# Moving Mamba's first gate projections into the last expert pairs, and narrowing the wait of the last gather

### Which function is being tuned?

```python
x = x + 0.5 * ffn(layernorm(x))       # 8 experts, top 2, hidden 512, relu
x = x + attn(layernorm(x))            # mamba2(rmsnorm(.)) + ., then a silu-gated MLP
x = x + 0.5 * ffn(layernorm(x))

def mamba2(u, ...):
    zxbcdt = einsum('bld,ed->ble', u, in_proj_w)   # z (gate, 256), xBC (512), dt (4)
    xBC = silu(causal_conv4(xBC) + conv_b)
    dt = softplus(dt + dt_bias)
    y = ssd(x * dt, -exp(A_log) * dt, B, C, 64) + D * x
    return einsum('ble,de->bld', rmsnorm(y * silu(z), w), out_proj_w)
```

### What does the change do?

In the last gather, the wait on VectorE's additions asks, for the second layer, for the additions up to the end of the first group (call 3) and no longer up to the end of the middle one (call 4). In call 2, VectorE's norm of quad 0 comes after pair 24 of 28, the transposes of quad 0 ahead of the down projection of pair 26, and the four gate projections ahead of that of pair 27, with ScalarE's parts to match; step -1 no longer does them.

```diff
@@ gather_last, GpSimd
-                    pool.wait_ge(combined, BEGIN[c] + TILES * (c // GROUPS))
+                    pool.wait_ge(combined, BEGIN[c] if c < GROUPS else BEGIN[c - 1] + TILES)
@@ experts, ScalarE
                     exps(c, j)
+                    if c == GROUPS - 1 and u == TR - 2:
+                        un_T(0, 0)
+                    if c == GROUPS - 1 and u == TR - 1:
+                        for i in range(QT):
+                            sz(0, 0, i)
@@ step, ScalarE
-                if ahead:
+                if ahead and n > 0:
                     un_T(n, v)
...
-                if n in Z_FIRST:
+                if n in Z_FIRST and n > 0:
                     for i in range(QT):
                         sz(n, v, i)
@@ experts, TensorE
                         turn(c + 1, u + 2 - TR, 0, u + 2 - TR)
+                    if c == GROUPS - 1 and u == TR - 2:
+                        turn_un(0)
+                    if c == GROUPS - 1 and u == TR - 1:
+                        for i in range(QT):
+                            z_proj(0, 0, i)
                     down_proj(c, e[2 * (u % 2):2 * (u % 2) + 2], j, u % 2)
@@ turn_of, VectorE
+                    if c == GROUPS - 1 and i == PAIRS[c] - 4:
+                        norm_both(0)
```

### What does the profiler show before the change?

The page is one execution under the profiler, slowest core; times in us unless marked ns, Lnnn a source line. Parts: engine busy times, 40 slices in busy tenths (PEclk is TensorE's granted clock), DMA queues, the critical chain, the costliest instruction groups (busy, mean ns, idle before and its releaser), DMA issues. The chain is left out here.

```text
span 1461.8 us, 32252 instructions
## 1 busy us (share of the span) xinstructions
PE 1273.4 (87%) x8731; PEld 1071.0 (73%) x8732; DVE 981.7 (67%) x3017; ACT 843.8 (58%) x2127; POOL 758.9 (52%) x1111
## 2 busy tenths in 40 slices
PE   4599999999677899999999999989888999999930
PEld 4499999999454566666667676666658999999930
DVE  6744655777476788898888778887637555447541
ACT  4256666666454565566667775556455666666610
POOL 1775666373255655555454433345750773771755
PEclk9999999999798899999999999999999999999975
DMA  9653333343000000000000000001011333442452
GB/s 344 230 161 104 106 109 118 92 124 92 15 15 15 15 13 10 9 16 1 1 1 1 1 2 1 1 5 69 37 51 45 113 117 96 121 122 78 121 151 65
DMA packets 119332, 101.96 MB, mean 70 GB/s; under 512 B 13600, under 2 KB 107808, under 8 KB 118688
## 3 DMA queue, kind: packets, MB, share of 16 engines
q1 hardware_dynamic: 102816, 66.82, 15.0%
q0 software_dynamic: 16384, 33.59, 7.8%
HBM read 49.50 MB, written 50.86 MB: 69 GB/s over the span
## 5 line engine op out<-in xcount | busy, mean ns | idle before, releaser
L469 POOL DMA_INDIRECT arena<-ys,pos x256 | 244.7, 956 | 171.6 <-issue 106.3
L457 POOL DMA_INDIRECT xs<-arena,pos x256 | 247.5, 967 | 165.8 <-DVE pos L1583 89.6
L1087 PE MATMUL bank<-arena 128*128 128x128 f32 x2432 | 298.3, 276 | 2.4 <-ACT arena L699 2.4
L1112 PE MATMUL bank<-W,arena 128*128 x2432 | 296.5, 275 | 1.7 <-DVE arena L1632 1.7
L1087 PEld LDWEIGHTS bank<-arena 128*128 128x128 f32 x2432 | 285.1, 193 | 3.7 <-ACT arena L699 3.7
L1112 PEld LDWEIGHTS bank<-W,arena 128*128 128x128 f32 x2432 | 283.5, 192 | 2.0 <-issue 1.9
L1632 DVE TENSOR_SCALAR arena<-bank,arena 128x128 f32<-128x128 f32 x608 | 171.2, 345 | 146.3 <-PE bank L1087 106.6
L708 ACT ACTIVATE arena<-W 128x516 f32 x304 | 177.2, 641 | 66.9 <-ACT arena L714 36.2
L714 ACT ACTIVATE arena<-bank,arena 128x128 f32<-128x128 f32 x608 | 173.1, 374 | 2.5 <-PE bank L1087 2.5
L699 ACT ACTIVATE arena<-bank 128x256 f32<-128x256 f32 (+1 forms) x152 | 62.2, 409 | 155.4 <-PE bank L1071 125.4
L1652 DVE TENSOR_TENSOR arena<-bank,B 128x128 f32<-128x128 f32 x304 | 74.4, 285 | 69.8 <-PE bank L1112 65.9
(11 more groups left out here) (272 smaller groups left out, 2345.1 us busy)
## 6 DMA issues: line engine op xcount, KB each, us to landing
arena<-xs SPq DMA_DIRECT2D x152, 128.0 KB
ys<-arena SPq DMA_DIRECT2D x152, 128.0 KB
W<-w2p SPq DMA_DIRECT2D x2, 2048.0 KB, 10.5
xs<-arena SPq DMA_DIRECT2D x1, 4096.0 KB, 28.7
xs<-arena,pos POOLq DMA_INDIRECT x256, 2.3
arena<-ys,pos POOLq DMA_INDIRECT x256, 2.5
xs<-arena SPq DMA_DIRECT2D x1, 3584.0 KB
out<-X SPq DMA_DIRECT2D x6, 512.0 KB, 5.5
```

The lines of the kernel that those rows point to most:

```text
L457: pool.indirect_dma_start(out=xs[c], out_offset=bass.IndirectOffsetOnAxis(ap=pos[g][:, w, t:t + 1], axis=0), in_=xn_tile(c, t), in_offset= ...
L469: pool.indirect_dma_start(out=rows[:, w, :], out_offset=None, in_=ys[c], in_offset=bass.IndirectOffsetOnAxis(ap=pos[c % GROUPS][:, w, t:t ...
L1087: last = pe.matmul(psHid[par][a][:, h * P:(h + 1) * P], w1c[2 * r + a][:, h * P:(h + 1) * P], xT[par][:, a * P:(a + 1) * P], start=True, s ...
L1112: last = pe.matmul(psOut[par][:, a * P:(a + 1) * P], Hh[par][:, h, a * P:(a + 1) * P], W2[:, ds(e[a], 1), h, :], start=(h == 0), stop=(h = ...
```

### What were the times without the change?

| what | value |
|---|---|
| median of 3 executions | 1469.49 us (1466.35 to 1470.86) |
| profiled execution | 1463.63 us, span 1461.8 us |
| PE / DVE / ACT / POOL busy | 87% / 67% / 58% / 52% of the span |
| mean granted TensorE clock | 0.959 of full speed |
| expert layer 1, Mamba, expert layer 2 | the first seam lies near 375 us, the last pair of the kernel is stored near 1403 us |

### Faster or slower?

| what | before | after |
|---|---|---|
| median | 1467.92 us, 4 executions (1465.66 to 1470.86) | 1453.64 us, 4 executions (1452.43 to 1454.25) |
| profiled execution, span | 1463.63 us, 1461.8 us | 1452.43 us, 1450.5 us |
| mean granted TensorE clock | 0.959 | 0.967 |

The account below looks back on a forecast made before the run. GpSimd's gathers were taken to set the time at the end, and TensorE's passage from dense work to waiting to cost time at Mamba's start. 7.7 + 3.0 + 0.5 = 11.2 us off 1469.5 gave 1458.3 us, range 1453.5 to 1463.

Parts of the forecast that it names:

- The last gather: End of the kernel: GpSimd's 8.01 us idle before the last gather becomes the ordinary 0.30 us gap, 7.7 us off.
- The order at Mamba's start: Start of Mamba: with turns and gate projections ahead of the last down projection, input projections start near 382.3 us, 3.0 us earlier.
- The clock during the input projections: Start of Mamba: input projections ran at clock 0.51; denser work just before them may spare part of that, 0.5 us.
- What follows hangs on them and should shift whole: Mamba after the input projections: everything behind depends on them and moves earlier by their full gain.
- The way it might have ended not faster: Mamba's start: delayed last store and deeper clock fall eat the tail's gain, near 1467 us; chances 0.04 same, 0.01 slower.

### Why was the prediction right in kind and short in size?

The forecast was 1458.3 us, 11.2 us less than before, with a range from 1453.5 to 1463; the kernel took 1453.64 us, 14.3 us below the 1467.92 us of the kernel before and at the lower edge of that range. Timed a second time it was 1454.59 against 1466.89 us, 12.3 us less. Two gains make it up. With the narrower wait of the last gather alone the kernel took 6.6 us less than before (4.3 to 9.0), because GpSimd's 8.01 us of idle time at the end became 0.30. With the moved norm, transposes and gate projections alone it took 6.0 us less (4.0 to 8.1). The forecast priced the first rightly. The term that failed is the second: it was put at 3.0 us for the order and 0.5 us for TensorE's clock, 3.5 us in all, and it measured 6.0. What it had wrong was the clock, taken for a small extra: of the 4.7 us that the traces show won at Mamba's first decay projection, some 1.6 are the new order and the rest is clock, and a later fall of the clock takes back some 3. Of the miss in absolute time (1458.3 against 1453.64 us), 1.6 us are not an error of the sum but of its base, a median of three executions, 1469.49 us, that lay above the later ones.

- **The last gather, forecast at 7.7 us: right.** The forecast said that GpSimd's idle time ahead of the last gather would shrink from 8.01 to 0.30 us, with everything behind it moving whole. In the trace the last gather follows the middle one after 0.30 us, and the stretch from the last middle additions to the last addition went from 39.9 to 32.2 us. With the narrower wait alone the kernel took 1460.91 us against 1467.21. The middle additions still happen; they no longer stand between two strings of gathers that use different buffers.

- **The order at Mamba's start, forecast at 3.0 us: the chain was right, but half of the gain was clock.** The chain foreseen was: the gate projections and their 1.28 us table load go ahead of the last down projection, which delays the last store, and that store's landing then releases the input projections near 382.3 us. They started at 382.22, released by that store, through VectorE. (The forecast's 379.2 + 2.7 is 381.9; the 0.4 us that it did not name is the step from the landing to TensorE, 0.45 us in the trace. The row at 371.74 from which it took the down projections begins inside them; only their end entered the sum.) Counted from the last up projection the input projections started 3.1 to 3.7 us earlier in all three traces of the new order. But with the old order kept, and matmuls of no use put into TensorE's waits there, they started 1.5 us earlier too. The order itself is therefore worth some 1.6 us at this point. The forecast had counted 3.6 us for gate projections that spanned 5.15 us before, at a clock of 0.50 from 380 to 385 us, and so had taken in some clock under the name of order.

- **The clock during the input projections, forecast at 0.5 us: mis-sized.** In the kernel before they took 5.11 us, at a granted clock of 0.51, that is at the lower of the two levels, 1.2 GHz. After the change they took 2.91 us in the first trace, 4.51 us in a second one and 4.29 us with the placing alone: 0.6 to 2.2 us less. Matmuls of no use in the old order's idle time brought them to 2.85 us with nothing moved, so it is the clock and not the new neighbours, and the kernel took 3.1 us less (0.7 to 5.4). The Trainium skill, "TensorE: Matmul & The Clock Gate", section "HAM oscillation — how this bites in real kernels", describes a matmul stream that waits, is throttled in the wait and starts its next piece cold; the trace agrees, with 0.50 in both kernels once TensorE had waited for GpSimd.

- **"What follows hangs on them and should shift whole": the step of the mechanism that failed.** At the first decay projection the new order had won 4.7 us (mean of three traces against two); at the sums of step 1, 1.5 us were left, and 2.0 us at step 15. Between the first decay and those sums the three traces of the new order took 48.0 to 48.1 us, the two of the old order some 44.9. In step 0 of the changed kernel the clock fell to 0.50 from 410 to 415 us, where the kernel before had 1.00. With TensorE's idle time there filled by useless matmuls the clock stayed at 1.00, that stretch took 44.0 us, step 1 came 2.8 us earlier than in the first trace of the changed kernel, and the kernel took 1450.85 us. So the 3 us were given back by the clock, not by a dependency. Why the clock falls there in the new order and not in the old stays open. The earlier start is not enough: with the old order filled at Mamba's start the first decay came 28.2 us after the last up projection, as early as with the placing alone (28.0), and the clock stayed at 1.00 from 405 to 440 us.

- **The way it might have ended not faster** (delayed store, deeper fall of the clock, the tail's gain eaten) had a true part, the fall of the clock in step 0, but that cost 3 us of the start's gain and nothing of the tail's.

- **What stays open is the start's worth in time.** The traces give 7.6 us at the end and 2.0 us at step 15, 9.6 us together; the timed runs give 12.3 and 14.3 us, and the placing alone 6.0 us (4.0 to 8.1). One trace is one execution, and executions of one kernel differ: the kernel before ran in 1461.87 to 1471.64 us, and its profiled execution, 1463.63 us, was among the quickest, while that of the placing alone, 1466.11 us, was the slowest of six. This scatter goes with the granted clock. Of 24 executions of the kernel before, the eight slowest had a mean clock of 0.955 to 0.957 and the eight fastest of 0.956 to 0.961. From step 15 of Mamba to the last middle additions, where no two of these kernels differ in their work, the four traces with a clock of 1.00 from 1050 to 1100 us took 396.4 to 396.7 us, the three with 0.97 there 397.8 to 398.1, and the one with 0.90, that of the placing alone, 401.0. Where the clock fell in the executions without a trace is not on record, so the 3 to 5 us between traces and times stay open.

With the old order kept, the narrower wait and TensorE's idle time filled, the kernel took 1453.89 us, beside 1454.59 us for the changed kernel on the same chip: what the placing brings could also be had, as far as these runs can tell, by keeping the clock up. Placing and filling together took 17.0 us off (13.8 to 20.2), filling without the placing 13.6 (10.1 to 17.2), both with the narrower wait; the intervals overlap, so whether the placing still adds something there is not shown.

### What carries over to other kernels?

A wait that covers more than the buffer it protects shows as one long idle row between two strings of otherwise even issues; on the path that ends last, the excess over the ordinary gap (here 8.01 - 0.30 us) is the gain, and in the traces it came whole (39.9 to 32.2 us for the tail). Work moved out of a stage that waits shortens its start, but count that gain only some steps further on, and by timed runs as well: here 4.7 us at the first decay were 1.5 us one step later in the traces, and 6.0 us (4.0 to 8.1) in time. Before fitting a difference of 2 or 3 us to a cause, see how far executions of one kernel lie apart.

### What was not expected of the hardware?

Useless matmuls in idle stretches made the kernel faster: six at Mamba's start in the old order took 3.1 us off (0.7 to 5.4), because the clock stayed at 1.00 from 375 to 390 us and the input projections took 2.85 instead of 5.11 us. And the stretches at half clock moved: in the kernel before step 0 ran at 1.00 from 410 to 425 us, in the changed one at 0.50 and 0.65 from 410 to 420 us, with the same work in the same order. No run here shows what moved them.
